# GpSimd makes the low halves of adj and xT, ScalarE copies adj_hi in the first layer norm, relu stays in PSUM

## What was changed

GpSimd takes over the subtractions for adj_lo and xT_lo from the third batch on; it does them once the first norm of the step is split, ahead of its two bias adds. ScalarE copies a piece of adj_hi after each piece of x1_hi in the first norm, for the batch that is split next. Relu is applied into the high part first and then in place in the PSUM bank, and DVE subtracts from the bank; the tile `relu` is gone. A batch's loads are issued adj first, then xT, then x, the second batch's too. For the first two batches DVE still does the subtractions. (In the file 28 empty lines at the top are gone too, so the lines of after have other numbers.)

```diff
             def load(i):
                 for half in range(2):
+                    tiles = half_of(half, T)
+                    sp.wait_ge(adj_split, i * T + ((half + 1) * T // 2 - T))
+                    sp.dma_start(adj_raw[:, tiles, :], adjT[i, :, tiles, :]).then_inc(adj_loaded[half], DMA)
+                for half in range(2):
                     cols = half_of(half, N)
                     sp.wait_ge(xT_split, i * 2 + (half - 1))
                     sp.dma_start(xT_raw[:, :, cols], xT[i, :, :, cols]).then_inc(xT_loaded[half], DMA)
                 sp.wait_ge(xb_ready, i * T)
                 sp.dma_start(x_raw[:, :, :], x[i]).then_inc(x_loaded, DMA)
-                for half in range(2):
-                    tiles = half_of(half, T)
-                    sp.wait_ge(adj_split, i * T + ((half + 1) * T // 2 - T))
-                    sp.dma_start(adj_raw[:, tiles, :], adjT[i, :, tiles, :]).then_inc(adj_loaded[half], DMA)
 
...
@@ -415,12 +386,15 @@
                 act.wait_ge(x1_ready, at(new, T, j + 1))
                 copy_hi(x1_hi[:, j, :], x1[:, j, :]).then_inc(x1_hi_ready, 1)
 
-            def norm1(new, turns=range(T + 1)):
+            def norm1(new, ahead, turns=range(T + 1)):
+
                 for j in turns:
                     if j < T:
                         std_1(new, j)
                     if j >= 1:
                         x1_split_hi(new, j - 1)
+                        if ahead is not None:
+                            split_adj(ahead, j - 1)
 
             def g(new, f):
                 act.wait_ge(p2_done, at(new, KF, f + 1))
@@ -428,8 +402,9 @@
 
             def relu_split(done, batch, f, bias, hi, ready):
                 act.wait_ge(done, at(batch, KF, f + 1))
-                act.activation(relu[:, f, :], bank_a[f][:, :], ACT.Relu, bias=bias[:, f:f + 1])
-                act.activation(hi[:, f, :], bank_a[f][:, :], ACT.Relu,
+                act.activation(hi[:, f, :], bank_a[f][:, :], ACT.Relu, bias=bias[:, f:f + 1])
+
+                act.activation(bank_a[f][:, :], bank_a[f][:, :], ACT.Relu,
                                bias=bias[:, f:f + 1]).then_inc(ready, 1)
 
             def x2(new, f):
@@ -450,17 +425,10 @@
                     act.activation(std2[:, j:j + 1], moments2[:, j, 1:2], ACT.Sqrt,
                                    bias=eps_col[:, :]).then_inc(std2_ready, 1)
 
-            def step(new, last=False):
+            def step(new, last=False, ahead=True):
                 old, nxt = before(new), before(new, -1)
-                if not last:
-                    split_adj(nxt, 0)
                 x3(old, 0)
-                if not last:
-                    split_adj(nxt, 1)
-                    split_adj(nxt, 2)
                 x3(old, 1)
-                if not last:
-                    split_adj(nxt, 3)
                 g(new, 0)
                 if not last:
                     split_xT(nxt, 0)
@@ -473,7 +441,7 @@
                     norm2(old)
                     h(nxt)
                     s2(new)
-                    norm1(nxt)
+                    norm1(nxt, before(new, -2) if ahead else None)
 
...
 
@@ -487,7 +455,7 @@
             h(FIRST)
             split_xT(second, 0)
             split_xT(second, 1)
-            norm1(FIRST)
+            norm1(FIRST, None)
             split_w(1)
             h(second)
             for k in range(T):
@@ -495,20 +463,21 @@
             g(FIRST, 0)
             g(FIRST, 1)
             split_w(2)
-            norm1(second, range(0, 1))
+            norm1(second, None, range(0, 1))
             split_w(3)
             act.wait_ge(b_loaded[1], DMA)
             act.wait_ge(b_loaded[2], DMA)
             x2(FIRST, 0)
             x2(FIRST, 1)
-            norm1(second, range(1, 2))
+            third = before(second, -1)
+            norm1(second, third, range(1, 2))
             s2(FIRST)
-            norm1(second, range(2, T + 1))
+            norm1(second, third, range(2, T + 1))
             with act.Fori(0, TURNS - 1) as turn:
                 for r in range(1, RING + 1):
                     step((turn, r))
             for r in range(1, RING + 1):
-                step((TURNS - 1, r), last=r == RING)
+                step((TURNS - 1, r), last=r == RING, ahead=r < RING - 1)
             norm2(before(LAST), range(0, 2))
             s2(LAST)
             norm2(before(LAST), range(2, 3))
@@ -593,11 +562,11 @@
 
             def x2(new, f):
                 dve.wait_ge(x2_hi_ready, at(new, KF, f + 1))
-                sub_hi(x2_lo[:, f, :], relu[:, f, :], x2_hi[:, f, :]).then_inc(x2_split, 1)
+                sub_hi(x2_lo[:, f, :], bank_a[f][:, :], x2_hi[:, f, :]).then_inc(x2_split, 1)
 
             def x3(old, f):
                 dve.wait_ge(x3_hi_ready, at(old, KF, f + 1))
-                sub_hi(x3_lo[:, f, :], relu[:, f, :], x3_hi[:, f, :]).then_inc(x3_split, 1)
+                sub_hi(x3_lo[:, f, :], bank_a[f][:, :], x3_hi[:, f, :]).then_inc(x3_split, 1)
 
             def norm2(old, turns=range(T + 1)):
 
@@ -629,19 +598,9 @@
 
             def step(new, last=False):
                 old, nxt = before(new), before(new, -1)
-                if not last:
-                    split_adj(nxt, 0)
                 x3(old, 0)
-                if not last:
-                    split_adj(nxt, 1)
-                    split_adj(nxt, 2)
                 x3(old, 1)
-                if not last:
-                    split_adj(nxt, 3)
                 g(new, 0)
-                if not last:
-                    split_xT(nxt, 0)
-                    split_xT(nxt, 1)
                 g(new, 1)
                 s3(old)
                 x2(new, 0)
@@ -717,14 +676,44 @@
                     pool.tensor_tensor(x1b[:, slot(batch), j, :], x1[:, j, :], b3_all[:, :],
                                        ALU.add).then_inc(x1b_ready, 1)
 
+            def split_adj(nxt):
+                s = slot(nxt)
+                for k in range(T):
+                    pool.wait_ge(adj_hi_ready, at(nxt, T, k + 1))
+                    pool.tensor_tensor(adj_lo[:, s, k, :], adj_raw[:, k, :], adj_hi[:, s, k, :].bitcast(F32),
+                                       ALU.subtract).then_inc(adj_split, 1)
+
+            def split_xT(nxt):
+                for half in range(2):
+                    cols = slice(half * N // 2, (half + 1) * N // 2)
+                    pool.wait_ge(xT_hi_ready, at(nxt, 2, half + 1))
+                    pool.tensor_tensor(xT_lo[:, :, cols], xT_raw[:, :, cols], xT_hi[:, :, cols].bitcast(F32),
+                                       ALU.subtract).then_inc(xT_split, 1)
+
+            def step(new):
+                nxt = before(new, -1)
+
+                pool.wait_ge(x1_split, at(new, T, T))
+                split_adj(nxt)
+                split_xT(nxt)
+                add_b0(nxt)
+                add_b3(new)
+
+            second = before(FIRST, -1)
             pool.wait_ge(b_loaded[0], DMA)
             add_b0(FIRST)
             pool.wait_ge(b_loaded[3], DMA)
             add_b3(FIRST)
-            with pool.Fori(0, TURNS) as turn:
+            add_b0(second)
+
+            pool.wait_ge(xT_split, 2 * 2)
+            pool.wait_ge(adj_split, 2 * T)
+            with pool.Fori(0, TURNS - 1) as turn:
                 for r in range(1, RING + 1):
-                    add_b0((turn, r))
-                    add_b3((turn, r))
+                    step((turn, r))
+            for r in range(1, RING):
+                step((TURNS - 1, r))
+            add_b3(LAST)
 
 
 
```

More of the change, by code:

```diff
@@ L91, in build @@
         x1b = sb("x1b", [P, RING, T, F], F32)
-        relu = sb("relu", [P, KF, N], F32)
         v2 = sb("v2", [P, T, F], F32)
```

## What the kernel has to compute

```python
# x (16, 512, 256), adj (16, 512, 512), W, W1, W2, W3 (256, 256), all float32
rows = adj.sum(axis=-1, keepdims=True)
h = x @ W + b
x = layernorm(x + (adj @ h) / rows)              # no scale, no shift, eps 1e-5
r = relu(adj @ (x @ W1) + b1)
r = relu(adj @ (r @ W2) + b2)
x = layernorm(x + adj @ (r @ W3) + b3)           # the output
```

## The kernel as it stood

| | |
|---|---|
| measured | 578.18 us (575.88 to 578.52) |
| span of the profiled execution | 575.6 us |
| PE busy | 554.5 us, 96% |
| PEld busy | 501.0 us, 87% |
| DVE busy | 447.7 us, 78% |
| ACT busy | 275.7 us, 48% |
| POOL busy | 118.0 us, 20% |
| DVE adj_lo, 64 pieces of 128x512 | 66.0 us, 1054 ns each |
| adj_raw half, issue to landing | 6.8 us |
| xT_raw half, issue to landing | 3.7 us |

### Its profile

How to read it: one execution, slowest core, us unless ns; L and a number is a source line. 1 busy time by engine, 2 the same in 40 slices (tenths; PEclk the granted TensorE clock), 3 DMA queues, 4 the chain that set the end, 5 groups by cost and what they waited for, 6 DMA issues and landing times.

```text
span 575.6 us, 10410 instructions
## 1 busy us (share of the span) xinstructions
PE 554.5 (96%) x3648; PEld 501.0 (87%) x3648; DVE 447.7 (78%) x1166; ACT 275.7 (48%) x645; POOL 118.0 (20%) x132
## 2 busy tenths in 40 slices
PE   4989999999999999999999999999999999999996
PEld 3878998979889798998979889797998989889885
DVE  5879778797887878778797887878778797887555
ACT  5346437364453635437364453735437364453531
POOL 1414023040411405013040311405013040311100
PEclk9989999999999999999999999999999999999999
DMA  6620050501405032050401405032050501400001
GB/s 210 211 109 2 1 184 0 175 10 51 133 0 182 0 104 78 0 182 0 163 20 48 134 0 182 0 109 73 0 182 0 164 19 46 138 1 38 1 2 73
DMA packets 19525, 43.53 MB, mean 76 GB/s; under 512 B 1968, under 2 KB 10928, under 8 KB 19504
## 3 DMA queue, kind: packets, MB, share of 16 engines
q1 hardware_dynamic: 19360, 43.00, 22.1%
q10 hardware_dynamic: 144, 0.26, 0.2%
HBM read 34.87 MB, written 8.39 MB: 75 GB/s over the span
## 4 chain that ended last, share of the span: by engine, by line
PE 56%; DVE 28%; issue 9%; ACT 5%; DMA 1%; DVEq 0%; SPq 0%
PE bank_b L180 13%; PE bank_b L182 12%; PE bank_b L181 12%; DVE adj_lo L524 8%; PE bank_a L180 7%; PE bank_a L181 6%; PE bank_a L182 6%; DVE v L572 4%; DVE x_lo L524 4%; DVE x L576 4%; DVE stats L580 4%; ACT std L411 3%; DVE moments L588 2%; DVE rstd L569 2%; DMA adj_raw<-in_adjT 1%
## 5 line engine op out<-in xcount | busy, mean ns | idle before, releaser
L717 POOL TENSOR_TENSOR x1b<-x,b_all 128x256 f32<-128x256 f32 x64 | 49.1, 770 | 405.9 <-DVE x L576 397.6
L524 DVE TENSOR_TENSOR x_lo<-relu,x_hi 128x512 fp32r<-128x512 f32 x64 | 51.7, 808 | 43.9 <-ACT x_hi L432 43.9
L411 ACT ACTIVATE std<-moments,eps_col 128x1 f32<-128x1 f32 x64 | 18.9, 295 | 129.4 <-DVE moments L588 129.4
L180 PE MATMUL bank_b<-h_hi,adj_hi 128*128 128x258 f32 x256 | 73.2, 286 | 4.6 <-DVE h_lo L524 2.9
L181 PE MATMUL bank_b<-h_lo,adj_hi 128*128 128x258 f32 x256 | 73.0, 285 | 0.0
L182 PE MATMUL bank_b<-h_hi,adj_lo 128*128 128x258 f32 x256 | 73.0, 285 | 0.0
L180 PE MATMUL bank_b<-s_hi,adj_hi 128*128 128x256 f32 x256 | 71.4, 279 | 0.9 <-DVE s_lo L524 0.9
L711 POOL TENSOR_TENSOR xb<-x_raw,b_all 128x256 f32<-128x256 f32 x64 | 69.2, 1112 | 11.6 <-DMA b_all<-in_b 11.6
L182 PE MATMUL bank_b<-s_hi,adj_lo 128*128 128x256 f32 x256 | 71.3, 279 | 0.0
L181 PE MATMUL bank_b<-s_lo,adj_hi 128*128 128x256 f32 x256 | 71.3, 278 | 0.0
L524 DVE TENSOR_TENSOR adj_lo<-adj_raw,adj_hi 128x512 fp32r<-128x512 f32 x64 | 66.0, 1054 | 1.5 <-ACT adj_hi L373 1.5
(11 more groups left out here) (70 smaller groups left out, 1554.2 us busy)
## 6 DMA issues: line engine op xcount, KB each, us to landing
adj_raw<-in_adjT SPq DMA_DIRECT2D x32, 512.0 KB, 6.8
xT_raw<-in_xT SPq DMA_DIRECT2D x32, 256.0 KB, 3.7
x_raw<-in_x SPq DMA_DIRECT2D x16, 512.0 KB, 4.7
out_y<-y SPq DMA_DIRECT2D x15, 512.0 KB, 2.8
w_raw<-in_w SPq DMA_DIRECT2D x3, 256.0 KB, 7.2
out_y<-y SPq DMA_DIRECT2D x4, 128.0 KB, 1.9
w_raw<-in_w ACTq DMA_DIRECT2D x1, 256.0 KB, 2.6
b_all<-in_b SPq DMA_DIRECT2D x2, 128.0 KB, 7.5
```

The source lines that it names most:

```text
L180: pe.matmul(acc, st[0], mv[0], start=start, stop=False)
L411: act.activation(std1[:, j:j + 1], moments1[:, j, 1:2], ACT.Sqrt, bias=eps_col[:, :]).then_inc(std1_ready, 1)
L524: return dve.tensor_tensor(lo, full, hi.bitcast(F32), ALU.subtract)
L717: pool.tensor_tensor(x1b[:, slot(batch), j, :], x1[:, j, :], b3_all[:, :], ALU.add).then_inc(x1b_ready, 1)
```

## Timing with the edit

The edit saved 1.7% of the run time.

The changed kernel takes 566.7 us (566.24 to 567.0) against 577.91 us before: the ratio is 0.9825, with a 95% interval of 0.9808 to 0.9842. The gain of 1.75% is clear of the spread (575.88 to 578.52 us before), but under 2%. The span of the profiled execution fell from 575.6 to 564.9 us, by 10.7 us.

What follows compares the result with a forecast made beforehand. TensorE, busy for 96% of the span, was taken to set the pace in the repeated part. 578.2 - 8.5 (steps) + 2.2 (start) = 571.9 us; predicted 571.8 us, range 567 to 577.5.

Steps and rivals of the forecast that it cites:

- holes before p6 and p3: TensorE in each step: late `x_lo` and `g_lo` cost 0.28 plus 0.26 us at p6, 0.27 us at p3.
- The term of the steps: Repeated part: six subtractions leaving DVE win three quarters of 0.8 us a step, 11 us over 14 steps: minus 8.5 us.
- The discount of a quarter: Repeated part: only three quarters of the 11 us over 14 steps was counted as won, minus 8.5 us.
- The term of the start: Start: the second batch's xT loads behind adj, so the first norm begins near 19 instead of 16.8 us: plus 2.2 us.
- the feared wait: Each step: if GpSimd needs over 3 us per subtraction, p0 waits over 1 us for `xT_lo`, 14 us in all, about 586.
- some 2 us of slack: Second norm of each step: contention with GpSimd costs DVE something, but inside some 2 us of slack.

## Review

### Why the prediction was right in direction and short in size

**Where the gain lies.** The prediction said that TensorE sets the pace and that only its holes before p6 and p3 of each of the 14 steps can be won, because the low halves `x_lo` and `g_lo` came late. That holds for most of it: the step fell from 34.57 to 33.59 us in the mean, TensorE's steady waits are gone, and 11.5 of the 13.7 us that the steps gave back are these holes with the longer first matmul behind each. The other 2.1 us are a faster p7.

**What closed the holes.** The prediction gave all of it to the six subtractions that leave DVE. They are enough by themselves, but not needed. The main cause of the measured gain is that the last `x_lo` and `g_lo` of a step now come ahead of p6 and p3, and two parts of the change each do that alone. With GpSimd's subtractions as the only change the kernel takes 564.96 us, and the last `x_lo` ends about 1.1 us ahead of p6. With nothing but relu applied in place in PSUM it takes 563.71 us, a ratio of 0.9756, with every step at 33.59 us: DVE's subtraction with both operands in SBUF took 1.24 us while GpSimd ran its b0 adds, and 0.68 us with one operand in PSUM; the last `x_lo`, behind it, moved up by 1.12 us, and the hole was 0.39 us. With the subtractions put back on DVE the changed kernel stays at 566.2 us. Each of the two parts moves the results by more than the hole, so the second to come adds nothing to the steps. The early copies of adj_hi with the new order of the later loads give 576.88 us, ratio 0.9993: nothing. The prediction did not count relu in PSUM at all; that step failed, and the size of the gain does not show it, since either part alone gives the same.

**The term of the steps, minus 8.5 us.** It was three quarters of an estimated 0.8 us a step. It measured 13.7 us: 0.98 us a step. The estimate itself was right: added up over the 14 steps from the starts of the matmuls, the hole before p6 was 6.2 us, the one before p3 2.3 us, and the first matmuls of p6 and p3 were 1.5 us each longer than afterwards, together 11.5 us or 0.82 us a step. Two things were wrong in the term. The discount of a quarter, some 2.8 us, had no ground, since the results came early by more than the holes (by 3.0 us before p6 and 1.2 us before p3). And 2.1 us came from a place that the prediction did not name: p7 took 5.65 us in ten of the 14 steps before and 5.44 us in all of them after. Why p7 was slower stays open.

**The term of the start, plus 2.2 us.** The mechanism was right: the second batch's xT waits behind adj, and the first norm with it. It measured 3.0 us at the first step. The norm itself began 4.3 us later (21.1 for 16.8 us), more than the 2.2 us that were estimated: the prediction had the copy of xT at 17 to 18 us and the norm near 19, but xT was issued at 12.9 us behind 1 MB of adj, its copy began at 19.1, and the norm 2.0 us after that. Of that 4.3, 1.3 us came back, and p3 explains it: in the kernel before, it took 4.29 us at a granted clock of 0.56 from 35 to 38 us, near the lower level of 1.2 GHz; in the changed kernel it took 2.74 us at 1.00. TensorE had been idle for 1.8 us a little earlier in both, so the idle alone does not tell why the clock fell in one. With the second batch's loads put back in the old order the kernel takes 562.58 us and its steps begin 4.3 us sooner (44.34 for 48.64 us), p3 at full clock in both. The start differs between executions with the clock: over eight profiled kernels the first step begins at 44.34 to 45.67 us with the old order and at 47.89 to 48.64 us with the new one, so the order costs some 3 us, and the predicted 2.2 us were too small by 0.8.

**GpSimd.** Expected 1.5 to 2.2 us for a 128x512 subtraction and 17 to 21 us for all its work in a step; measured 1.30 us and 13.2 us (255.57 to 268.74 us). xT was ready at 263.1 us and p0 began at 272.4 us, so the feared wait never came near. The cost to the second norm, which the prediction put inside some 2 us of slack, did not show, but only because relu is in PSUM. With relu in SBUF and everything else changed the kernel takes 569.09 us: one of DVE's subtractions stood for 3.30 us while GpSimd ran four adds, 2.6 us longer than usual, and p0, 3.43 us for 2.88, waited for the norm behind it; that came in eight of the 14 steps.

**The sum.** 13.7 minus 3.0 is the 10.7 us by which the span fell; predicted were 6.3. The time of 566.7 us lies 5 us under the predicted 571.8 and just beyond the low end of the range, 567; as a ratio it is 568.1 us out of the 578.18 us from which the forecast started, inside the range.

**The contention.** Beside GpSimd a subtraction of DVE with two operands in SBUF is longer (1.24 us), one with an operand in PSUM is not (0.68 to 0.69 us). The Trainium skill, page "SBUF — State Buffer", section "SBUF: two separate sides", describes the pair of ports that GpSimd and VectorE share as an exclusive lock: a GpSimd instruction, or a DVE instruction with two SBUF inputs beside a GpSimd instruction that reads SBUF, holds it to its end while the other blocks. The traces agree where the two alternate: in the kernel before, adds ended at 260.14, 261.29, 262.46 and 263.62 us and DVE's subtractions at 260.69, 261.84, 263.01 and 264.17 us, each 0.55 us behind an add, and the adds grew from 0.74 us to 1.2 us. Who waits is not settled by the order of start alone: with relu in SBUF a subtraction that began at 98.98 us ended 0.55 us behind the last of four adds, three of which began after it (99.59 to 100.98 us).

### What to carry to other kernels

When TensorE waits a few tenths of a microsecond in each step, ask for the one result that is late and by how much; any single part that brings it forward by more than that wins all, and the others add nothing there, while their own costs stay. Look for a DVE operation with two SBUF inputs that is nearly twice as long beside GpSimd as alone (here 1.24 for 0.68 us): reading one input from the PSUM bank where it already lies can remove the contention without moving any work. Check a new order of loads at the start apart from the repeated part: here it cost some 3 us that the steps had to earn back.

### What the runs showed that was not expected

- p7 runs at two paces. In the kernel before, a tile of p7 (12 matmuls) took 1.41 us in ten of the 14 steps (0.118 us each) and 1.36 us (0.113 us each) in the other four and in every step after. The slow pace shows in the two kernels with the holes alone (with the early copies as the only part it was six of 14 steps), but steps with a hole had the fast pace too, so the hole by itself does not bring it. DVE and ScalarE work as usual there, and no wait is shown; the reason was not found.
- DVE can lose several turns in a row. With relu in SBUF one `x_lo` waited for four adds of GpSimd (3.30 us for 0.68), while the b0 adds of the kernel before alternated with DVE's subtractions one by one. What decides between the two patterns was not found.
- Moving six subtractions a step, with which 92 us of DVE's busy time went, is worth no more to the steps than moving the home of one operand: 14 steps take 470.3 us with both, 470.2 us with relu in PSUM alone.
